# An earlier start for the attention, routing in smaller last batches, expert 0's weights split ahead, and a residual taken through PSUM

## The chip, the cores and the metric

One core of one Trainium2 chip runs the whole program. The metric is the time of one execution on the device in microseconds (us); the median of three runs is compared. The profiler adds a record of one execution, and all rows below come from that one.

## The reference

A small language-model tower over 4 sequences of 2048 tokens (8192 tokens, 256 channels), in fp32:

```python
h = tok_ref(x, mask, emb, pca, proj_w, proj_b, fus_w, fus_b, ln_g, ln_b)
h = h + attn_ref(layernorm(h), ...)      # linear attention, then a top-2 MoE
h = h + ffn_ref(layernorm(h), ...)       # soft MoE with 64 experts x 32 slots

# tok_ref: embedding, and a 3-wide window mean of a 20-number lookup
lengths = maximum(sum of the mask over the window, 1)
cont = (sum of masked pca over the window / lengths) @ proj_w + proj_b
fused = concat([emb[ids], cont]) @ fus_w + fus_b        # then a layer norm

# attention: 16 heads of 16, chunks of 64 tokens, a running state S, Z
q, k = phi(rope(x @ Wq + bq)), phi(rope(x @ Wk + bk)); v = x @ Wv + bv
S += k^T v;  Z += sum k;  out = sigmoid(x @ Wg + bg) * (q S / (q Z + 1e-6))
x1 = x + out @ Wo + bo

# moe: top 2 of 8 experts of width 1024, each with 1280 places
out[tok] += gate * (gelu(xf[tok] @ W1[e] + b1[e]) @ W2[e] + b2[e])

# ffn: soft routing
logits = x @ phi_w^T + phi_b             # 8192 x 2048
D, C = softmax over an expert's 32 slots, softmax over the 64 experts
y = C @ (tanh(layernorm(D^T x)) @ expert_w + expert_b)
```

## The kernel before

The 8192 tokens are 64 tiles of 128. One array, `res`, holds the residual of all of them in the core's memory throughout. The stages follow each other, each a block in which every engine has an instruction stream written out by hand with semaphores between them.

**Attention** (`attention_phase`, L137 to 840). It has a set-up and then 80 steps (`supersteps`, L246), of which step i works on five tiles at once: tile i is embedded and normalised (a), tile i-1 is normalised again (a1), tile i-2 gets q, k, v and gate (b), tile i-3 its state and numerator (c), tile i-4 its output product (d), and i-5 its router product (e). In the set-up SyncE (SP) loads everything; ids and mask are held broadcast to 128 partitions x 2048. VectorE (DVE) makes the one-hot rows (`one`) and the windowed rows (`win`, divided by `length` with a full-width reciprocal, L623, and a product on GpSimd (POOL), L538), which go to `feat_dram` and come back tile by tile (L316). DVE then writes the biases as hi and lo rows (L626 to L640) and splits the weights into an fp32r high part and a low part (L117 to L121). The bias rows of the token table are added by two late one-row loads, into `contT` and `mtab`. ScalarE (ACT) issues ten 1 MB DMAs that fill `xd_dram`, the table of tokens sorted by expert, with zeros, and GpSimd waits for those before step 0.

In a step TensorE (PE) does, in its order before: first half of the state (`kv`, L354), transposes of xa (tile b), of `att` (tile d) and of q (tile c), second half of the state, on odd steps the router logits of two tiles (L390), the q/k projection, the numerator (L409), the token product (L418, into PSUM bank `p_tok`), transposes of xr (L424), the v/gate projection, the output product, and, once per routing batch, the rank product (L442, also in `p_tok`, which therefore waits until ACT has read tile a from that bank). DVE does the rope (L713 to L721), the statistics, ph (L749), x1 (L755) and the routing's small operations; ACT does the scalings, exp, tanh and the high parts; GpSimd does the inverse roots (a power, L543), gain and shift (L584, L585), the residual addition (L591) and, from the moment a batch is ranked, two indirect scatters per step (L572), one tile each, for its two experts.

**Routing.** `ROUTED` lists the batches of tiles that are ranked together: seven of 8 tiles and two of 4. The stages LOGITS to SCATTER follow at fixed steps 5 to 11 after the batch's last tile. `srow`, the places for the scatters, has two buffers, so DVE's write of it (L829) waits until the scatters of the batch before last are done.

**Experts** (`expert_phase`, L865). Each expert's W1 and W2 (2 MB) are loaded, DVE makes the high part in four pieces (L1060, L1061), and GpSimd the low part (L1025). The first expert's four pieces come first of all in the stage; 40 blocks of 256 rows follow.

**Dispatch** (`dispatch_phase`). 8 groups of 8 tiles; each group's tiles are first completed in four pairs by a chain of stages, three steps per pair: fetch of both experts' rows (GpSimd, L1312), `residual` (DVE, four products with a running sum, L1364), statistics, 1/std, `normal` (ACT, L1283), transposes into `p_t` (PE, L1237), high and low parts. The first group's chain stands alone ahead of the loop; that of group g+1 runs beside the 16 steps of group g. A step of the loop makes logits of 128 tokens x 1024 slots (PE, L132), three passes over them on DVE (L1394, L1396, L1399), exp on ACT, a halving sum and a division on GpSimd (L1327, L1332), and adds up the slots (L1260). One reduction, L1403, closes each group. After it come the soft experts and the combination, which the change doesn't touch.

Of the kernel before, what the change touches and what calls it, by code (L numbers as in the profile page):

```python
# [19 lines left out]
P = 128  # L20
# [9 lines left out]
ROUTE = 8  # L30
ROUTED = [(8 * b, 8) for b in range(7)] + [(56, 4), (60, 4)]
# [105 lines left out]
def attention_phase(nc, io, feat_dram, xd_dram, yd_dram, res, gates, rows):  # L137
# [4 lines left out]
    with ExitStack() as ctx:  # L142
# [6 lines left out]
        raw = sb("raw", [P, DH, 4 * D])  # L149
        w_hi = sb("w_hi", [P, DH, 4 * D], F32R)  # L150
        w_lo = sb("w_lo", [P, DH, 4 * D], F32R)
        raw_o = sb("raw_o", [P, DH, D])
        wo_hi = sb("wo_hi", [P, DH, D], F32R)
        wo_lo = sb("wo_lo", [P, DH, D], F32R)
# [5 lines left out]
        bias = sb("bias", [P, 5 * D])  # L160
        bias_hl = sb("bias_hl", [P, 5 * D], F32R)
# [11 lines left out]
        fus = sb("fus", [P, 2 * DH, D])  # L173
        mtab = sb("mtab", [64, D])
        half = sb("half", [P, 1])
# [5 lines left out]
        mpad, opad = (room[:, (5 + k) * SEQ + 2 * k:(6 + k) * SEQ + 2 * k + 2] for k in range(2))  # L181
        zero = sb("zero", [P, D])
# [42 lines left out]
        srow = sb("srow", [P, 2, TOP, ROUTE], U32)  # L225
# [3 lines left out]
        loaded, loaded2 = sem("loaded"), sem("loaded2")  # L229
        tok_in, stored, cleared, filled = sem("tok_in"), sem("stored"), sem("cleared"), sem("filled")  # L230
        feat_made, summed, averaged = sem("feat_made"), sem("summed"), sem("averaged")
        su_pe, su_dve = sem("su_pe"), sem("su_dve")
        FILLED, SPLIT, TABLES, TURNED, MIXED, READY = range(1, 7)
# [8 lines left out]
        N_LOAD = 16  # L242
# [12 lines left out]
        LOGITS, CHOICE, SECOND, PICKED, RANKED, PLACED, GATES, SCATTER = 5, 6, 7, 8, 9, 10, 11, 11  # L255

        def batch_at(i, stage):
            for b, (t, n) in enumerate(ROUTED):
                if t + n + stage == i:
                    return b  # L260
            return None
# [8 lines left out]
        def ranked_until(i):  # L270

            return sum(t + n + PICKED <= i for t, n in ROUTED)

        @block.sync
        def _(sp):
# [3 lines left out]
            for b in range(BATCH):  # L279
                ld(ids[32 * b:32 * b + 32, :], io["x"][b:b + 1, :].broadcast_to([32, SEQ]), tok_in)  # L280
                ld(msk[32 * b:32 * b + 32, :], io["mask"][b:b + 1, :].broadcast_to([32, SEQ]), tok_in)
# [315 lines left out]
        def _(dve):  # L597
# [58 lines left out]
            def step(i, u):  # L656
# [15 lines left out]
                if has(c):  # L672
                    masked_state(0)
# [1176 lines left out]
```

## Time and profile before

| | |
|---|---|
| median of 3 runs | 2928.43 us (2927.92 to 2931.36) |
| the profiled execution's own time | 2932.36 us |
| its span, first to last instruction | 2930.6 us |
| mean granted TensorE clock | 0.922 of full speed |
| busy share PE, DVE, POOL, ACT | 87%, 71%, 52%, 40% |

The profiled execution is 3.9 us (0.13%) above the median and 1.8 us above its own span. By stage of the span: attention's set-up 0 to 76, its steps to about 808, the rest of the scatters to 848, a gap to 875, experts to 1352, tables of the soft routing to 1376, start of the dispatch to 1430, dispatch loop to about 2255, soft experts to 2345, combination to 2930. Busy shares are means over stages; what a change in one of them is worth is read in that stage from the wait that ends last. PE's clock is granted at one of two levels, 2.4 GHz (1.00) or 1.2 GHz (0.50), and the figure of a stretch is the mean.

### The profile page before, as it was taken

The numbers are of one execution on the slowest core, as the hardware profiler recorded it, in microseconds if no ns is written. First come the engines' busy times: TensorE is split into PE (matmuls) and PEld (weight loads), VectorE is DVE, ScalarE is ACT, GpSimd is POOL, SyncE is SP. The second block draws the span as 40 slices with busy tenths as digits, with TensorE's granted clock in tenths as the row PEclk, the third lists the DMA queues.
The fourth block names the chain that finished last, engine by engine and source line by source line (L and its number), as shares of the span: only waits on it lengthen the run. The fifth ranks groups of instructions, "written<-read, shape, count | busy, mean of one in ns | idle before, by whom it ended". The sixth has DMA issues, their size and how long they took to land. (4 is left out here: it accounts for less than half of the span.)

```text
span 2930.6 us, 43465 instructions
## 1 busy us (share of the span) xinstructions
PE 2563.0 (87%) x14839; PEld 2024.5 (69%) x14839; DVE 2086.3 (71%) x3542; ACT 1177.1 (40%) x2316; POOL 1517.8 (52%) x1629
## 2 busy tenths in 40 slices
PE   0799888988819999995599999999999589999999
PEld 0566666666619999995365555555555279999999
DVE  6576666666626665563599999999986567777775
ACT  0565555555404333331233333333332145555554
POOL 0555666666551222221567666766754135555556
PEclk9898888888859999997799999999999589999999
DMA  9000000000023222211223232323322854444441
GB/s 245 5 4 13 27 26 19 14 14 13 10 61 94 75 79 86 87 51 53 72 97 105 96 105 101 107 92 104 105 90 80 251 175 138 137 130 140 134 131 58
DMA packets 169005, 250.57 MB, mean 85 GB/s; under 512 B 33812, under 2 KB 83506, under 8 KB 168282
## 3 DMA queue, kind: packets, MB, share of 16 engines
q1 hardware_dynamic: 142904, 201.88, 21.0%
q0 software_dynamic: 15488, 35.49, 4.2%
q10 hardware_dynamic: 10402, 10.49, 1.1%
q8 instruction: 120, 1.97, 0.3%
q14 instruction: 91, 0.75, 0.1%
HBM read 141.04 MB, written 115.34 MB: 87 GB/s over the span
## 5 line engine op out<-in xcount | busy, mean ns | idle before, releaser
L1260 PE MATMUL disp_a<-disp_w,disp_xn 128*128 128x512 f32 x1024 | 461.6, 593 | 3.9 <-DVE slots_acc L1422 2.2
L1729 POOL TENSOR_TENSOR comb_c_lo<-comb_cc,comb_c_hi 128x512 fp32r<-128x512 f32 x256 | 330.2, 1293 | 252.2 <-ACT comb_c_hi L1706 240.0
L1297 ACT ACTIVATE disp_w<-disp_w 128x1024 f32<-128x1024 f32 x128 | 135.6, 1060 | 535.6 <-DVE disp_w L1399 535.6
L1260 PEld LDWEIGHTS disp_a<-disp_w,disp_xn 128*128 128x128 f32 x1024 | 193.4, 189 | 202.4 <-issue 181.7
L1682 PE MATMUL comb_y<-all_hi,comb_c_hi 128*128 128x256 f32 x1024 | 297.9, 291 | 4.2 <-POOL comb_c_lo L1729 4.2
L1682 PE MATMUL comb_y<-all_hi,comb_c_lo 128*128 128x256 f32 x1024 | 290.4, 284 | 0.0
L1682 PE MATMUL comb_y<-all_lo,comb_c_hi 128*128 128x256 f32 x1024 | 290.3, 283 | 0.0
L1327 POOL TENSOR_TENSOR disp_halves<-disp_w 128x512 f32<-128x512 f32 x128 | 165.4, 1292 | 197.4 <-ACT disp_w L1297 196.9
L1718 ACT ACTIVATE comb_e<-comb_l 128x512 f32<-128x512 f32 x256 | 153.0, 598 | 264.6 <-PE comb_l L1666 264.1
L132 PE MATMUL disp_l<-all_hi,disp_xT_hi 128*128 128x512 f32 x512 | 238.3, 465 | 16.1 <-ACT disp_lb L1299 15.9
L1332 POOL TENSOR_TENSOR disp_w<-disp_w,disp_ru 128x1024 f32<-128x1024 f32 x128 | 248.5, 1942 | 5.4 <-DVE disp_ru L1410 5.4
L1757 DVE TENSOR_TENSOR comb_s<-comb_s,comb_e 128x512 f32<-128x512 f32 x224 | 156.2, 697 | 110.4 <-ACT comb_e L1718 107.4
L1682 PEld LDWEIGHTS comb_y<-all_lo,comb_c_hi 128*128 128x128 f32 x1024 | 196.1, 191 | 12.6 <-issue 3.6
L132 PE MATMUL disp_l<-all_hi,disp_xT_lo 128*128 128x512 f32 x512 | 203.4, 397 | 0.0
L132 PE MATMUL disp_l<-all_lo,disp_xT_hi 128*128 128x512 f32 x512 | 203.2, 397 | 0.0
L1682 PEld LDWEIGHTS comb_y<-all_hi,comb_c_hi 128*128 128x128 f32 x1024 | 196.9, 192 | 8.6 <-POOL comb_c_lo L1729 4.7
L1682 PEld LDWEIGHTS comb_y<-all_hi,comb_c_lo 128*128 128x128 f32 x1024 | 196.9, 192 | 0.0
L1394 DVE TENSOR_REDUCE disp_mb<-disp_l 128x32 f32<-128x1024 f32 x128 | 154.2, 1204 | 45.0 <-PE disp_l L132 44.3
L132 PE MATMUL moe_ph<-moe_xT_hi,moe_w_hi 128*128 128x256 f32 x640 | 183.5, 287 | 0.0
L1312 POOL DMA_INDIRECT disp_yb<-scratch_expert_rows,all_rows x128 | 132.2, 1033 | 98.1 <-DVE all_res L1364 39.9
L1014 ACT ACTIVATE moe_hid<-moe_ph,moe_b 128x256 f32<-128x256 f32 x320 | 152.2, 476 | 74.2 <-PE moe_ph L132 72.9
L132 PE MATMUL moe_ph<-moe_xT_lo,moe_w_hi 128*128 128x256 f32 x640 | 180.2, 282 | 0.0
(261 smaller groups left out, 7237.0 us busy)
## 6 DMA issues: line engine op xcount, KB each, us to landing
scratch_logits<-disp_lb SPq DMA_DIRECT2D x128, 512.0 KB, 2.7
comb_lt<-scratch_logits SPq DMA_DIRECT2D x64, 1024.0 KB, 5.1
moe_raw<-L_attn_W SPq DMA_DIRECT2D x16, 1024.0 KB, 6.9
sexp_ew<-L_ffn_expert_w SPq DMA_DIRECT2D x64, 256.0 KB, 3.7
scratch_dispatched<-att_zero ACTq DMA_DIRECT2D x10, 1024.0 KB
moe_xrow<-scratch_dispatched SPq DMA_DIRECT2D x40, 256.0 KB, 4.4
scratch_expert_rows<-moe_y POOLq DMA_DIRECT2D x40, 256.0 KB, 3.0
out<-all_res SPq DMA_DIRECT2D x16, 512.0 KB, 7.0
```

The source lines that it names most:

```text
L132: mm = pe.matmul(out, lhs, rhs, start=first and i == 0, stop=last and i == n - 1)
L1014: act.activation(hid[:, m, :], p_h[m % 4][:, 0:R], ACT.Gelu, bias=b1[:, ep, m:m + 1]).then_inc(S["gelu"], 1)
L1260: mm = pe.matmul(p_a[bank % 3][:], xn[:, g % 2, 2 * m + a, h * (P + 1):h * (P + 1) + P], w[:, k % RING, a * QS:(a + 1) * QS], start=m == 0 ...
L1297: act.activation(w[:, k % RING], w[:, k % RING], ACT.Exp).then_inc(S["e"], 1)
L1312: pool.indirect_dma_start(yb[:, a, c, :], None, yd_dram, bass.IndirectOffsetOnAxis(ap=rows[:, c, 2 * n + a:2 * n + a + 1], axis=0), bounds ...
L1327: pool.tensor_tensor(halves[:, k % 2], v[:, :, 0:SOFT_P // 2], v[:, :, SOFT_P // 2:SOFT_P], ALU.add).then_inc(S["halved"], 1)
L1332: pool.tensor_tensor(v, v, ru[:, k % 2].rearrange("p (n a) -> p n a", a=1).broadcast_to([P, PE_N, SOFT_P]), ALU.mult).then_inc(S["d"], 1)
L1394: st.did(dve.tensor_reduce(mb[:], by_expert(l), X, ALU.max))
L1682: mm = pe.matmul(p_y[bank % 3][:, a * D:(a + 1) * D], lhs[:, k % WEIGHTS, cs], rhs[:, j, :], start=j == 0 and a == 0 and n == 0, stop=j == ...
L1718: act.activation(e[:, k % EXPS, :], p_l[k % 2][:], ACT.Exp).then_inc(S["e"], 1)
L1729: pool.tensor_tensor(c_lo[:, k % WEIGHTS, :], cc[:, k % WEIGHTS, :], c_hi[:, k % WEIGHTS, :].bitcast(F32), ALU.subtract).then_inc(S["clo"], 1)
L1757: ins = dve.tensor_tensor(p_s[c % 3][:], p_s[c % 3][:], e[:, k % EXPS, :], ALU.add)
```

## The change

1. Attention's set-up: the window's length is computed on a 64 x 130 tile (nine small loads of the mask on ACT's queue), written to `len_dram` and read back broadcast; the biases of the token table come in as small matmuls; ACT and GpSimd split the weights, DVE only writes the bias rows; PE waits for these at step 2 alone. The zero fill goes from ACT's queue ahead of the loop to SP's queue in steps 1 to 10. Loads stand in another order, with the rope tables last.
2. Attention's weights lie in the arrays of an expert's weights. At step 56 SP loads expert 0's weights into them, DVE splits them after its last step, and the expert stage begins with its weights made.
3. Routing: six batches of 8 and four of 4 tiles, the latter with shorter distances; the ranks go into `p_tr` instead of `p_tok`; `srow` has three buffers.
4. A new order of PE's work in a step: `kv` 0, transposes of att and q, q/k projection with `kv` 1 between its halves, and the transposes of xa of the next step's tile b at the end of the step. ACT does mn and ex ahead of the copy of xrT; DVE does xaT_lo ahead of the first masked state.
5. Dispatch: ACT writes the first expert's row times its gate into `p_t`, DVE adds the second in PSUM (two operations) and then the sum to `res` (two more). The stages of the chain stand one step later from `RSTD` on, `yb` and `halves` have other buffers, and PE's transposes wait for the next pair's residual, as both use `p_t`.

```diff
-ROUTED = [(8 * b, 8) for b in range(7)] + [(56, 4), (60, 4)]
+ROUTED = [(8 * b, 8) for b in range(6)] + [(4 * b, 4) for b in range(12, 16)]
...
+            t, n = ROUTED[b]
+            return t + n + ((5, 6, 7, 8, 9, 10, 11, 11) if n == ROUTE else (5, 6, 6, 7, 8, 8, 9, 9))[stage]
...
+                if 1 <= i <= N_SLOT // P // ZT:
+                    k = i - 1
+                    sp.dma_start(xd_dram[k * P * ZT:(k + 1) * P * ZT, :].rearrange("(a p) d -> p a d", a=ZT),
+                                 zero[:].rearrange("p (a d) -> p a d", a=1).broadcast_to([P, ZT, D])).then_inc(tab_in, 16)
+                if i == NT - 8:
+                    sp.wait_ge(w_low, 2 * DH + DH)
+                    sp.dma_start(next_raw[:, 0:DH * HID].rearrange("p (k n) -> p k n", k=DH),
+                                 io["W1"][0:1].rearrange("a (k p) n -> p (a k) n", p=P)).then_inc(loaded, 16)
...
-                    kv(c, (u - 3) % 4, 1)
+                if a == 2:
+                    pe.wait_ge(su_dve, BIASED)
+                    pe.wait_ge(w_low, 2 * DH + DH)
...
+                    split_product(pe, bank[:], halves[0:1], first=False, last=False)
+                    if between is not None:
+                        between()
+                    split_product(pe, bank[:], halves[1:2], first=False).then_inc(S[done], 1)
...
-                    wait(pe, S["norm1"], min(a + 1, NT))
-                    wait(pe, S["lcopy"], pairs_until(a))
-                    o, end = D + 2 * N_EXP, D + 2 * N_EXP + (n + 1) * N_EXP
+                    wait(pe, S["atT_lo"], min(max(d + 1, 0), NT))
+                    o, end = D, D + (n + 1) * N_EXP
...
+                if has(a - 1):
+                    n = a - 1
+                    pe.wait_ge(S["xa"], n + 1)
+                    wait(pe, S["xaT_lo"], n)
+                    wait(pe, S["xrT"], n - 3)
+                    for k in range(DH):
+                        mm = pe.transpose(p_xt[:, k * P:(k + 1) * P], xa[:, n % 2, k * P:(k + 1) * P], ident)
+                    mm.then_inc(S["xaT"], 1)
...
             act.wait_ge(loaded, N_LOADED)
+            for k in range(DH):
+                act.activation(raw[:, k, :], raw[:, k, :], ACT.Copy, scale=sc1[:, k:k + 1]).then_inc(w_high, 1)
+            act.copy(wo_hi, raw_o)
...
+                    if n < ROUTE:
+                        pool.wait_ge(S["xr"], min(t + SC + 1, NT))
...
+            dve.wait_ge(loaded, N_LOADED + 32)
+            for piece in range(2 * DH):
+                c = slice(piece * HID, (piece + 1) * HID)
+                split_weights(st, next_raw[:, c], next_raw[:, c], next_hi[:, c], next_lo[:, c], sc2[:, piece:piece + 1] if piece < DH else None)
...
-        FETCH, RESIDUAL, RSTD, NORMAL, TURN, HIGH, LOW = 0, 2, 3, 4, 6, 6, 7
+        FETCH, SCALE, RESIDUAL, RSTD, NORMAL, TURN, HIGH, LOW = 0, 2, 3, 4, 5, 7, 7, 8
...
+                if n >= MP and m < MP - 1:
+                    pe.wait_ge(S["h2"], 2 * (n + 2))
...
+            def scale(n):
+                act.wait_ge(S["gat"], 64 * (n + 1))
+                wait(act, S["xTlo"], n - 1 if n >= MP and n % MP > 0 else n)
+                for a in range(2):
+                    t = 2 * n + a
+                    act.activation(p_t[:, a * D:(a + 1) * D], yb0[:, a, :], ACT.Copy, scale=gates[:, 0, t:t + 1]).then_inc(S["scaled"], 1)
...
-                wait(pool, S["h2"], 2 * n)
+                wait(pool, S["h2"], 2 * (n - 1))
+                wait(pool, S["scaled"], 2 * n)
...
+                    st.did(dve.scalar_tensor_tensor(part, yb1[:, n % 2, a, :], gates[:, 1, t:t + 1], part, ALU.mult, ALU.add))
+                st.sync()
+                for a in range(2):
+                    t = 2 * n + a
+                    dve.tensor_tensor(res[:, t, :], res[:, t, :], p_t[:, a * D:(a + 1) * D], ALU.add).then_inc(S["h2"], 1)
```

## Rows read from the trace of the kernel before

**Rows 1.** DMA queues in 0 to 80 us: packets, MB, share of 16 engines.
```profile
q1 hardware_dynamic: 13480, 7.53, 44.6%
q10 hardware_dynamic: 10402, 10.49, 39.7%
```
**Rows 2.** Timeline of set-up: start us, us, engine, line, tiles, count, idle before.
```profile
14.12 1.23 DVE L613 CAST all_res<-all_res 128x2048 f32<-128x2048 int32 x1 [10.48 <-DMA all_res<-mask_BS_i]
...
30.42 12.95 DVE L623 RECIPROCAL all_res<-all_res 128x2048 f32<-128x2048 f32 x1
43.46 4.50 POOL L538 TENSOR_TENSOR all_res<-all_res 128x2048 f32<-128x2048 f32 x1 [42.88 <-DVE all_res L623]
...
44.75 3.88 DVE L627 CAST att_bias_hl<-att_bias 1x1280 fp32r<-1x1280 f32 x1
...
67.92 1.88 PE L336 MATMUL att_wo<-att_fus,att_embT 128*32 128x256 f32 x4 [6.41 <-DMA att_contT<-L_tok_proj_b]
...
76.62 0.24 POOL L548 TENSOR_SCALAR att_ve<-att_mv 128x1 f32<-128x1 f32 x1 [28.67 <-DVE att_mv L734]
```
**Rows 3.** Line L755 (x1 of each tile) in 70 to 820 us: durations, first and last start.
```profile
L755 DVE TENSOR_TENSOR att_x<-att_wo,att_xln x64: 412/418/426, 113.9 to 807.2; 128x256 f32<-128x256 f32 x64
```
**Rows 4.** Two stretches of attention's steps: us; busy us (count) per engine; PE clock; DMA.
```profile
100.00:273.00 173.00, 157.86 (x834) 118.29 (x833) 118.37 (x321) 99.83 (x262) 92.03 (x180) 0.88 0.02 6
300.00:745.00 445.00, 390.36 (x2033) 294.33 (x2033) 294.13 (x838) 234.90 (x628) 299.87 (x508) 0.86 0.06 18
```
**Rows 5.** Waits of 300 to 745 us: us in total, times, longest us.
```profile
PE att_kv L354 <- DVE att_ph L749: 28.0, 25, 2.2
PE att_tok L442 <- issue: 13.0, 5, 3.4
```
**Rows 6.** Timeline of GpSimd: one step from its first to the next first.
```profile
558.00 0.23 POOL L548 TENSOR_SCALAR att_ve<-att_mv 128x1 f32<-128x1 f32 x1
...
568.99 0.23 POOL L548 TENSOR_SCALAR att_ve<-att_mv 128x1 f32<-128x1 f32 x1
```
**Rows 7.** Timeline of 408 to 425 us: a tile's token product and, later, its xa.
```profile
408.36 0.70 PE L418 MATMUL att_tok<-att_mtab,att_feat 64*128 64x256 f32 x2
...
422.57 0.51 ACT L503 ACTIVATE att_xa<-att_xln,att_rr 128x256 f32<-128x256 f32 x1 [0.66 <-POOL att_rr L543]
```
**Rows 8.** Timeline after the last tile: its root on GpSimd, the last batch's places.
```profile
808.29 0.57 POOL L543 TENSOR_TENSOR att_rr<-att_ssq,att_half 128x1 f32<-128x1 f32 x1 [0.83 <-ACT att_junk L531]
...
836.40 0.17 DVE L829 CAST att_srow<-att_rowf 128x8 uint32<-128x8 f32 x1 [16.09 <-DMA scratch_dispatched<-att_xr,att_srow]
```
**Rows 9.** Line L572, the scatters, in 809.5 to 850 us.
```profile
L572 POOL DMA_INDIRECT scratch_dispatched<-att_xr,att_srow x30: 972/972/1036, 809.7 to 846.9; - x30
```
**Rows 10.** Timeline of the expert stage's start.
```profile
863.15 1.09 PE L953 MATMUL moe_px<-moe_ident,moe_xrow 128*128 128x128 f32 x4 [44.68 <-DMA moe_xrow<-scratch_dispatched]
...
866.58 7.76 POOL L1025 TENSOR_TENSOR moe_w_lo<-moe_raw,moe_w_hi 128x1024 fp32r<-128x1024 f32 x3 [0.63 <-DVE moe_w_hi L1061]
...
875.17 0.56 PE L132 MATMUL moe_ph<-moe_xT_hi,moe_w_hi 128*128 128x256 f32 x1
```
**Rows 11.** Groups of 1375 to 2200 us: busy us, mean ns; idle before, releaser.
```profile
L1297 ACT ACTIVATE disp_w<-disp_w 128x1024 f32<-128x1024 f32 x119 | 126.1, 1059 | 497.3 <-DVE disp_w L1399 497.3
...
L1364 DVE SCALAR_TENSOR_TENSOR all_res<-disp_yb,all_gates,all_res 128x256 f32<-128x256 f32 x128 | 124.4, 1012 | 38.6 <-DMA disp_yb<-scratch_expert_rows,all_rows 37.3
...
L1237 PE MATMUL disp_t<-disp_ident,disp_xn 128*128 128x128 f32 x128 | 21.2, 293 | 47.6 <-ACT disp_xn L1283 47.6
L1422 DVE TENSOR_TENSOR slots_acc<-disp_a,slots_acc 128x512 f32<-128x512 f32 x50 | 32.0, 682 | 0.0
```
**Rows 12.** Line L1364 at the start of the dispatch, 1376 to 1430 us.
```profile
L1364 DVE SCALAR_TENSOR_TENSOR all_res<-disp_yb,all_gates,all_res x16: 477/482/486, 1386.1 to 1421.7; 128x256 f32<-128x256 f32 x16
```
**Rows 13.** Line L1403, which closes a group, in 1720 to 1860 and 2150 to 2300.
```profile
L1403 DVE TENSOR_REDUCE all_smax<-disp_mq x2: 2044/2050/2057, 1737.5 to 1841.6; 128x256 f32<-128x1024 f32 x2
...
L1403 DVE TENSOR_REDUCE all_smax<-disp_mq x2: 1968/2012/2056, 2154.6 to 2254.4; 128x256 f32<-128x1024 f32 x2
```

More of the change, by code:

```diff
@@ L270, in ranked_until @@
         def ranked_until(i):
-            return sum(t + n + PICKED <= i for t, n in ROUTED)
+            return sum(step_of(b, PICKED) <= i for b in range(len(ROUTED)))
         @block.sync
@@ L362, in step @@
                     kv(c, (u - 3) % 4, 0)
-                if has(b):
-                    pe.wait_ge(S["xa"], b + 1)
-                    wait(pe, S["xaT_lo"], b)
-                    wait(pe, S["xrT"], b - 3)
-                    for k in range(DH):
-                        mm = pe.transpose(p_xt[:, k * P:(k + 1) * P], xa[:, (u - 2) % 2, k * P:(k + 1) * P], ident)
-                    mm.then_inc(S["xaT"], 1)
                 if has(d):
@@ L372, in step @@
                     wait(pe, S["atT_lo"], d)
+                    wait(pe, S["rread"], ranked_until(i - 2))
                     for k in range(DH):
@@ L516, in step @@
                     act.activation(ex[:], mn[:], ACT.Exp, scale=-1.0).then_inc(S["ex"], 1)
+                if has(e):
+                    act.wait_ge(S["xrT_ps"], e + 1)
+                    wait(act, S["logit"], e // 2)
+                    act.copy(xrT[:, (u - 5) % 2, :, :].rearrange("p k n -> p (k n)"), p_xt[:, 0:D]).then_inc(S["xrT"], 1)
+                if has(b):
                     act.wait_ge(S["vg"], b + 1)
@@ L536, in _ @@
             pst = Steps(pool, S["psteps"])
-            pool.wait_ge(summed, 1)
-            pool.tensor_tensor(win, win, length, ALU.mult).then_inc(averaged, 1)
+            for k in range(DH):
+                pool.wait_ge(w_high, DH + k + 1)
+                pool.tensor_tensor(w_lo[:, k, :], raw[:, k, :], w_hi[:, k, :].bitcast(F32), ALU.subtract).then_inc(w_low, 2)
+            pool.tensor_tensor(wo_lo, raw_o, wo_hi.bitcast(F32), ALU.subtract).then_inc(w_low, DH)
             pool.wait_ge(su_dve, READY)
-            pool.wait_ge(filled, 16 * (N_SLOT // P // 8 + 1))
             def rsqrt(out, src):
@@ L611, in _ @@
+            st.link(dve.reciprocal(inv[:], inv[:]))
+            dve.engine_nop().then_inc(su_dve, 1)
             dve.wait_ge(tok_in, N_TOK_IN)
             row, isb = cst[:, C_ROW:C_ROW + 1], cst[:, C_ISB:C_ISB + 1]
+            dve.tensor_scalar(one, ids, row, isb, ALU.is_equal, ALU.max).then_inc(feat_made, 1)
             st.did(dve.tensor_copy(mpad[:, 1:SEQ + 1], msk))
-            st.link(dve.tensor_scalar(one, ids, row, None, ALU.is_equal))
+            dve.wait_ge(feat_made, 1)
+            st.sync()
@@ L1032, in store @@
                 pool.sem_inc(S["y_free"], 1)
-            for piece in range(4):
-                low(0, 0, piece)
+            pool.sem_inc(S["w_part"], 4)
             def run(j):
@@ L1084, in out_rows @@
                                   b2[:, ep:ep + 1, :].broadcast_to([P, R // P, D]), ALU.add).then_inc(S["y_done"], 1)
-            for piece in range(4):
-                high(0, 0, piece)
+            dve.sem_inc(S["w_hi"], 4)
             s0 = st.n
```

290 lines of the change are left out of this document (150 added, 140 removed).

## The prediction, made before the changed kernel ran

> **What bounds the kernel now.** I read the busy shares by slice and the stage windows first: most of the span is PE at work, but the change touches only attention, the start of the experts and the dispatch, and each has a bound of its own. *Set-up:* nothing but DMA and DVE works. The queues took 84% of 16 engines over 80 us [rows 1], and beside them DVE's chain runs from the landing of ids and mask through a 12.95 us reciprocal and GpSimd's product to PE's first product and a 6.41 us wait for a one-row load; GpSimd, where the steps' chain begins, starts at 76.62 [rows 2]. *Steps:* x1 of the tiles starts at 113.93 for the first and 807.24 for the last, 11.0 us apart on average [rows 3]. PE is busy 157.9 of 173 and 390.4 of 445 us, but at clocks 0.88 and 0.86 [rows 4]: part of the busy time is work at the 1.2 GHz level, which the trace shows after idles of 1.4 to 3.4 us, before `kv` (waits for ph) and before the rank product (waits for `p_tok`) [rows 5]. Once scatters run, GpSimd is as tight: one step lasts from 558.00 to 568.99, nearly all filled [rows 6]. *Tail:* 30 scatters follow the last root at 808.29, to 847.8 [rows 8, 9]. *Experts' start:* PE stands 12.0 us between its first transposes and first product, while the weights are split [rows 10]. *Dispatch:* groups take 104.1 us with the chain beside them and 99.8 without [rows 13].
>
> **Set-up.** Taken off DVE: reciprocal 12.95 and the wait for the product; added: five small operations on 64 x 130, a store and a read back of the lengths (1 MB). Ids land at 14.12 [rows 2]; the lengths should be back about 24. The 10.5 MB of zeros leaves this stretch. Queue 1's 7.53 MB alone are 0.446 x 80 = 35.7 us of all engines [rows 1], 4.74 a MB; with 1 MB more for the lengths 40.4, and with the gaps of a start I take 45 for the landing of the last ropes (40 to 52). Behind it ACT scales and rounds the weights: a 128x1024 activation takes 1.06 [rows 11], four of them, a half one, a table load of about 1.3: 6.1. GpSimd's low parts stand in part beside that: 2.6 each for two pieces (7.76 for three, [rows 10]) and 1.3 for wo; the last ends about 57. Its queue holds step 0 behind them, so step 0's first GpSimd operation comes at 57.9 in place of 76.62. The token table needs no late load, so PE's 6.4 us wait is gone, and DVE's bias rows end by about 51, beside this. **-18.7** (-26 to -13). The lower gain is for a late landing, the higher if the zeros' absence speeds the loads.
>
> The zeros come back as ten 1 MB stores in steps 1 to 10, one a step ahead of the next feat load. At queue 10's price, 0.397 x 80 / 10.25 = 3.1 us a piece [rows 1], each fits into a step of about 10 us in which the DMA share is 0.02 [rows 4]. I cost it at nothing; without that cover each step would lose up to 3.1, 31 in all.
>
> The Trainium skill, SBUF - State Buffer, section Who interferes with whom, says that casts on VectorE in their two-port mode and GpSimd lock each other out for whole instructions. The row agrees: the bias cast took 3.88 beside GpSimd's 4.50 product [rows 2]. By that rule moving the split to ACT is sound, as it says that ACT waits for nobody.
>
> **Steps.** The new order fills two holes. The transposes of xa now stand at the step's end, so the first thing after `kv` 0 no longer waits for ACT's and DVE's parts, and `kv` 1 lies inside the projection; ph comes earlier, since ACT's mn and ex aren't behind the xrT copy. The waits for ph are 28.0 us in 445 and the rank wait 13.0 [rows 5], about 1.0 us a step. Up to step 19 no scatter runs. A step there takes about 10.6 us, with PE busy 9.65 of it at 0.88; all its work at full clock is some 8.6. I take half of what 0.6 to 1.3 a step in 16 steps can give: **-10** (0 to -20). From step 19 GpSimd's own work is 299.9 of 445 us by the group's rows [rows 4], but its step is a chain through ACT and back: of the 10.99 us [rows 6] only some 0.3 to 0.7 is slack, and the average of 11.35 over tiles 15 to 57 has about 0.65 more. The rank wait goes, which also delayed GpSimd, but PE still idles some, so the clock stays near 0.87: 41 steps x 0.32 = **-13** (0 to -29). The double issue of scatters in steps 61 to 63 is in the tail.
>
> The new wait: PE's transposes of xa(i-1) at the end of step i wait for ACT's xa, and all of step i+1 is queued behind. From the token product to xa it is 14.7 us now [rows 7]. The product lies some 5.5 us into a step by the durations ahead of it, the transposes at the end of the next one: 2T - 5.5 must be 14.7, T of 10.1. Steps are longer than that, so it costs nothing at T = 11 and stops the gain below 10.1.
>
> **Tail.** The last batch is placed two steps earlier and DVE's 16.09 us wait for `srow` [rows 8] goes with the third buffer. Pairs of scatters move into steps 61 to 66. A scatter takes 1.28 from start to start (37.1 / 29, [rows 9]). With 128 scatters as before, those issued in steps cost the same as in the tail, but they fill GpSimd's idle there (about 1 to 2 us a step in 61 to 66, where PE's queue still runs): the end at 808.29 + 24 + some 8 of lag, less the two batches' head start, about 10 earlier: **-10** (-17 to -3). DVE's split of expert 0 (ten passes over 128x1024, at most two 0.68 each by a 128x512 pass [rows 11]: 9 to 14 us) begins when the last places are made, about 820, and lies beside the scatters; if it came after them it would cost all of that.
>
> The same page's rule speaks against this: scatters' descriptors are written by GpSimd through the shared port, and DVE's two-port casts and scalings would lock it out for their own length, six of the ten passes, some 4 to 6 us in all. That is inside the range above; the 30 scatters stand at 0.972 with a longest of 1.036 [rows 9] beside DVE's small routing operations, which don't show it.
>
> **Experts' start.** With the weights made, PE goes from its transposes at 863.15 through ACT's cast and DVE's low part to the first product in some 1.7 us in place of 12.02 [rows 10]: **-10.3** (-11.5 to -8). SP's 2 MB load stands no longer ahead of the row loads; the raw buffer is also free earlier for expert 1.
>
> **Dispatch.** The four products average 1012 ns over 128, but 482 ns in the 16 at the start [rows 11, 12], so 1087 in the loop: (128 x 1012 - 16 x 482) / 112. A pair costs 4.35 there and 1.93 at the start. After: two operations with a PSUM operand and two of the same kind; half of a 512-wide one with one such operand is 0.34, and the start's 0.48 is the upper end [rows 11, 12]: 1.6 to 1.9, so DVE gets back 2.4 a pair. What PE can gain is what a group with the chain has over one without, 104.1 - 99.8 = 4.3 [rows 13], less its own four turns of 0.66 (21.2 / 32, [rows 11]): 1.7 a group, 11.8 in seven groups. **-9** (-12 to 0) in the loop. At the start, where the four pairs run one after the other, each gets two ACT activations of about 0.5: **+4** (+3 to +6). Net **-5**, rounded with the overlap of the fetches to **-6** (-10 to +6). The new waits: PE's turn waits for the next pair's residual on DVE, and its 12 logits products are queued behind it; there are three steps between pairs and DVE works at about a step's lag, so I cost it at nothing, and at up to 6 in the range.
>
> The skill's rule on ports says that a DVE operation with two SBUF inputs contends with GpSimd's reads and one with at most one does not; the rows agree (1087 beside GpSimd, 482 alone), and by it the two last additions, one operand in PSUM, are free of it as well.
>
> **Sum.** -18.7 - 10 - 13 - 10 - 10.3 - 6 = -68. The profiled span of 2930.6 becomes 2862.6; the median stood 2.2 below the span, so 2860.4, **2860**. Added straight the ends are -114 and -18; they won't fall together.
>
> **The rivals.**
> *Steps as before (0.20).* GpSimd's chain and the half clock keep the pace, and what PE gains stands before the next wait. For it: 10.99 a step on GpSimd [rows 6]. Then -45: 2883.
> *The order lifts the clock (0.12).* With both holes gone PE stays at 2.4 GHz, and GpSimd's slack goes too: -20 and -27 in the steps, -92: 2836. Against it: other waits of PE for ph stay.
> *Slower (0.06).* The loop from the token product to xa^T becomes the bound. 2T - 5.5 = loop; it eats the other -45 and 6 more if T is 11.0 + 51 / 63 = 11.8, which is a loop of 18.1 in place of 14.7 [rows 7], for example with xa's root behind GpSimd's scatters. At 12.5 a step it would be 2928.4 - 45 + 63 x 1.5 = 2978; a third of its chance lies nearer to no change than 0.2%.
> *The set-up stays (0.05).* If the landing of the last ropes stays at 60, as it would be if the small loads hold the queue, the gain there is 3, the sum -52: 2876.
>
> **How the numbers follow.** 2860 has 0.57, within 2842 to 2878; the range 2826 to 2890 takes in most of the first two rivals and leaves out some 0.17. A change of 0.2%, 5.9 us, is about what a measurement of this kernel can tell from none. Faster by more than that 0.94 (all but the slower rival), within it 0.02, slower 0.04.
>
> **What would show it.** GpSimd's first L548 at 58; x1 of tile 0 to 63 in 670 us in place of 693; no wait of PE for the rank product; PE's wait for xa small; last scatter about 10 us sooner after the last root; first expert product 1.7 us after the transposes; groups of 102.6 to 103 us in the dispatch; the DVE products near 0.45. It is wrong if PE's clock in the steps falls below 0.82, if PE waits on xa each step, or if the last load of the set-up lands after 52.

## The result and the profile after

The changed kernel takes 2891.83 us (median of 4 runs, 2887.23 to 2896.96), the kernel before 2929.89 beside it (2927.92 to 2934.59): a ratio of 0.9868, with a 95% interval of 0.9846 to 0.9890. It is 38 us faster. Forecast were 68 us, 2860 with a range to 2890, so the time lies outside the range, and the fault is in one stage. The profiled execution took 2896.96 us, with a span of 2895.3 and a clock of 0.919. By stage, from starts of the same instructions in both traces (us):

| stage, from and to | before | after | change | forecast |
|---|---|---|---|---|
| start to x1 of tile 0 | 113.9 | 96.4 | -17.5 | -18.7 |
| x1 of tile 0 to tile 15 | 159.2 | 154.2 | -5.0 | -10 |
| x1 of tile 15 to tile 63 | 534.1 | 561.2 | **+27.1** | **-13** |
| x1 of tile 63 to the last scatter's end | 40.6 | 27.2 | -13.4 | -10 |
| last scatter to the first expert product | 27.3 | 14.6 | -12.7 | -10.3 |
| experts and tables | 499.2 | 499.9 | +0.7 | 0 |
| start of the dispatch | 52.1 | 55.5 | +3.4 | +4 |
| dispatch loop, to the last reduction of maxima | 828.0 | 805.4 | -22.5 | -9 |
| from there to the first soft expert | 15.1 | 18.9 | +3.7 | 0 |
| the rest | 661.1 | 662.0 | +0.9 | 0 |
| span | 2930.6 | 2895.3 | -35.3 | -68 |

The forecasts for the dispatch, +4 and -9, stand in the sum rounded to -6.

The set-up, in the timeline (start, duration, engine, line; rows of before: [rows 2]):

```profile
17.13 0.39 PE L354 MATMUL att_tr<-att_cst,att_emb 32*128 32x32 f32 x2 [17.13 <-DMA att_projT<-L_tok_proj_b]
...
45.34 2.19 ACT L502 ACTIVATE first_raw<-first_raw,att_sc 128x1024 f32<-128x1024 f32 x2 [35.92 <-DMA att_rope<-rope]
...
49.13 6.47 POOL L584 TENSOR_TENSOR first_lo<-first_raw,first_hi 128x1024 fp32r<-128x1024 f32 x2 [48.55 <-ACT first_hi L506]
...
56.91 0.24 POOL L594 TENSOR_SCALAR att_ve<-att_mv 128x1 f32<-128x1 f32 x1
```

The last rope table landed at 45.3, which lets ScalarE scale the weights; GpSimd's low parts end ahead of its first step operation at 56.91, in place of 76.62. The steps tell another story. First x1 of all tiles, then two stretches (us; busy us and counts of PE, PEld, DVE, ACT, POOL; clock, DMA share, GB/s), then TensorE's waits in 300 to 745 us (total, times, longest); before: [rows 3 to 5].

```profile
L801 DVE TENSOR_TENSOR att_x<-att_wo,att_xln x64: 409/418/426, 96.4 to 811.8; 128x256 f32<-128x256 f32 x64
```

```profile
96.00:250.00 154.00, 141.16 (x769) 102.09 (x768) 105.82 (x295) 89.10 (x241) 87.56 (x165) 0.93 0.11 36
300.00:745.00 445.00, 408.17 (x1962) 292.12 (x1961) 282.37 (x834) 228.38 (x608) 299.64 (x490) 0.81 0.07 22
```

```profile
PE att_qk L408 <- DVE att_xaT_lo L720: 20.5, 31, 1.2
...
PE att_xt L483 <- ACT att_xrT L560: 11.8, 13, 1.5
...
PE att_kv L380 <- DVE att_ph L795: 4.5, 22, 0.2
```

The two holes that the new order was to fill are filled: the wait for ph fell from 28.0 us to 4.5, and the rank product waits no more. TensorE is busy 408 of 445 us where it was 390, with fewer products (1962 for 2033): the busy time is work at the lower clock, 0.81 for 0.86. A new wait of at most 1.2 us, 31 times and 20.5 us in all, stands ahead of the q/k product, where the kernel before has 4.8 us in seven waits. A step of 10 to 11 us now alternates with one of 13 to 14. By the starts of x1 and the granted clock between them, 20 of the 42 steps from tile 15 to 57 last over 12 us, 13.7 on average at a clock of 0.63, and the other 22 last 10.3 at 1.00; before it was 12 of 14.3 at 0.69 and 30 of 10.2 at 0.96. The loss is these eight more long steps. The timeline shows one fast step and then the slow one:

```profile
411.42 0.40 PE L132 MATMUL att_qk<-first_hi,att_xaT_hi 128*128 128x512 f32 x1
411.65 0.40 PE L132 MATMUL att_qk<-first_lo,att_xaT_hi 128*128 128x512 f32 x1
...
417.17 0.97 POOL L622 DMA_INDIRECT scratch_dispatched<-att_xr,att_srow  x1 [0.30 <-issue]
...
418.65 0.41 PE L483 MATMUL att_xt<-att_cst,att_xa 128*128 128x128 f32 x2
...
420.04 0.56 ACT L571 ACTIVATE att_n<-att_tok,att_nb,att_rs 128x256 f32<-128x256 f32 x1 [0.97 <-POOL att_nb L596]
...
420.90 0.36 ACT L515 CAST att_xaT_hi<-att_xt 128x256 fp32r<-128x256 f32 x1
...
421.29 0.42 DVE L720 TENSOR_TENSOR att_xaT_lo<-att_xt,att_xaT_hi 128x256 fp32r<-128x256 f32 x1 [1.75 <-ACT att_xaT_hi L515]
...
421.77 0.79 PE L408 MATMUL att_qk<-first_hi,att_ones_r 128*128 128x512 f32 x1 [1.19 <-DVE att_xaT_lo L720]
...
422.36 0.63 PE L132 MATMUL att_qk<-first_hi,att_xaT_hi 128*128 128x512 f32 x1
422.79 0.63 PE L132 MATMUL att_qk<-first_lo,att_xaT_hi 128*128 128x512 f32 x1
```

In the fast step a product starts every 0.23 us, the pace of 2.4 GHz. The transposes of xa are done by 419.1, but their copy xaT_hi is the next step's first instruction on ScalarE and stands behind `n` and the square of x1, and `n` waits for GpSimd, which has just issued its two scatters. VectorE's low part follows, and TensorE stands idle for 1.19 us. From then on products come every 0.43 us, the 1.2 GHz level, until 431.9. So the idle of 1.2 us is followed by ten of half speed:

```profile
408.10:421.60 13.50, 12.25 (x83) 9.32 (x81) 8.23 (x25) 8.30 (x24) 8.75 (x15) 1.00 0.05 18
421.60:431.80 10.20, 10.03 (x29) 6.67 (x30) 6.73 (x20) 3.85 (x9) 7.46 (x12) 0.50 0.06 20
```

The clock falls 18 times in 300 to 745 us in either trace, but stays down for 10.0 us on average in place of 7.2. Nine of the 18 falls after the change stand near an idle of 1.2 us ahead of the q/k product, and nine near one of 0.5, behind an idle of 0.4 to 1.5 us ahead of the transposes of xa, 2 to 3 us earlier. That GpSimd catches up in the slow step, so that the next is fast again, is my reading; e7 below bears on it.

The Trainium skill, TensorE: Matmul & The Clock Gate, section A second HAM failure mode: psum-queue depth-cycling, says that frequent short idles between groups of products are enough to make the clock go up and down between its levels. The trace agrees, with idles of 0.5 and 1.2 us ahead of the q/k product.

The tail, the experts' start and the dispatch (rows of before: [rows 9, 10, 13]): the scatters left after the last step; GpSimd's scatters and VectorE's split of expert 0's weights beside them; TensorE's first two steps of the expert stage; the reduction that closes a group, in two stretches; the two new operations on the gate's products; the end of the dispatch.

```profile
L622 POOL DMA_INDIRECT scratch_dispatched<-att_xr,att_srow x20: 967/971/1562, 810.2 to 838.0; - x20
```

```profile
831.76 1.56 POOL L622 DMA_INDIRECT scratch_dispatched<-att_xr,att_srow  x1 [0.31 <-DMA scratch_dispatched<-att_xr,att_srow]
832.39 0.69 DVE L120 CAST first_hi<-first_raw 128x1024 fp32r<-128x1024 f32 x1
...
851.15 1.94 PE L1003 MATMUL moe_px<-moe_ident,moe_xrow 128*128 128x128 f32 x8 [29.18 <-DMA moe_xrow<-scratch_dispatched]
...
853.64 0.58 PE L132 MATMUL moe_ph<-moe_xT_hi,first_hi 128*128 128x256 f32 x1 [0.55 <-DVE moe_xT_lo L1115]
```

```profile
L1466 DVE TENSOR_REDUCE all_smax<-disp_mq x2: 2053/2053/2053, 1708.5 to 1809.7; 128x256 f32<-128x1024 f32 x2
...
L1466 DVE TENSOR_REDUCE all_smax<-disp_mq x2: 1956/2008/2059, 2114.5 to 2214.4; 128x256 f32<-128x1024 f32 x2
```

```profile
L1334 ACT ACTIVATE disp_t<-disp_yb,all_gates 128x256 f32<-128x256 f32 x64 | 28.0, 473 | 24.3 <-DMA disp_yb<-scratch_expert_rows,all_rows 24.3
L1429 DVE SCALAR_TENSOR_TENSOR disp_t<-disp_yb,all_gates,disp_t 128x256 f32<-128x256 f32 x64 | 25.7, 447 | 24.6 <-ACT disp_t L1334 24.6
```

```profile
2217.66 1.28 POOL L1389 TENSOR_TENSOR disp_halves<-disp_w 128x512 f32<-128x512 f32 x1 [3.87 <-DVE disp_ru L1473]
...
2220.86 8.62 PE L1310 MATMUL disp_a<-disp_w,disp_xn 128*128 128x512 f32 x16 [2.98 <-POOL disp_w L1394]
```

Groups with the chain beside them take 101.2 us in place of 104.1, the one without 99.9 (before 99.8). The product with an operand in PSUM takes 447 ns, and the old form averaged 1012 [rows 11]. At the end GpSimd's halving waits 3.87 us for VectorE's reciprocal; e11 below tests whether the single buffer is why.

### The profile page after: what moved, and what is told of

Read it like the earlier page. It is cut to its first block and busy times, and to the rows that moved or that the text cites. A ratio compares the mean times of both kernels' runs of the same rounds, so it can differ in the third digit from the quotient of the medians.

```text
span 2895.3 us, 43659 instructions
## 1 busy us (share of the span) xinstructions
PE 2605.2 (90%) x14846; PEld 2039.1 (70%) x14846; DVE 2014.5 (70%) x3575; ACT 1206.9 (42%) x2386; POOL 1517.4 (52%) x1627
## 5 line engine op out<-in xcount | busy, mean ns | idle before, releaser
L1833 DVE TENSOR_TENSOR comb_cc<-comb_e,comb_s 128x512 f32<-128x512 f32 x256 | 172.2, 679 | 6.8 <-POOL comb_c_lo L1790 5.7
L1767 ACT CAST comb_c_hi<-comb_cc 128x512 fp32r<-128x512 f32 x256 | 157.0, 614 | 19.2 <-PE comb_y L1743 12.0
```

The lines of the kernel that those rows point to most:

```text
L1767: act.copy(c_hi[:, k % WEIGHTS, :], cc[:, k % WEIGHTS, :]).then_inc(S["chi"], 1)
L1833: dve.tensor_tensor(cc[:, k % WEIGHTS, :], e[:, k % EXPS, :], p_s[c % 3][:], ALU.mult).then_inc(S["c"], 1)
```

## The experiments

Theory A after reading the traces: the new order (part 4) makes the steps slower, through the queue place of xaT_hi, a short idle of TensorE and its clock. The rivals: the steps suffer from the other parts; GpSimd sets the pace whatever TensorE does; or the idle itself and the amount of work cost, not the clock. e7, e11 and e13 ran once; the others were timed beside the kernel before, whose median stood at 2929.1 to 2931.6.

**e1: part 4 undone, all else as changed.**

```diff
+                if has(b):        # ahead of att's transposes, as before
+                    pe.wait_ge(S["xa"], b + 1)
...
-                    project(0, p_qk, "qk", second_half)
+                second_half()
...
-                if has(a - 1):    # xa's transposes at the step's end
```

> The changed kernel with part 4 alone undone: TensorE's, ScalarE's and VectorE's order in a step as before, all else changed. In the changed kernel x1 of tile 0 to 63 takes 715.4 us, before 693.3. Theory A (the new order makes the steps slower: xa is transposed at the end of a step, but its copy to xaT_hi stands in ScalarE's queue behind `n`, which waits for GpSimd; TensorE then idles 1.2 us ahead of the q/k product and its clock falls for most of a step): 685 to 695 us for the 63 steps, about 2868 us in all, 20 to 30 below the changed kernel. Rival B (the steps are slower because of the other parts: zero fill in steps 1 to 10, rank product in p_tr, weights in another array): stays at 712 to 718 us, about 2892. Rival C (the order helps and hides another loss): above 725 us, over 2900.

2848.7 us, ratio 0.9725 (0.9709 to 0.9741). The 63 steps take 672.0 us, and the clock in 300 to 745 us is 0.87. So the new order costs 43 us in this kernel, more than the 20 to 30 of theory A, and everything else in the change gains 21 in the 63 steps (693.3 to 672.0): with the order of before, the change as a whole would have brought 80 us.

**e2: part 4 alone in the kernel before** (the same edits, the other way).

> The kernel before with part 4 alone. Theory A: the 63 steps take some 715 us in place of 693, in all about 2950 us, and TensorE's wait of the q/k product for VectorE's xaT_lo appears in place of the wait for ph. Rival B: no change or faster, 2900 to 2930. The rank wait (13 us in 445 before) stays here in both.

2951.1 us, ratio 1.0070 (1.0048 to 1.0093): slower by 22. The 63 steps take 711.0 in place of 693.3. The clock and the wait in 300 to 745 us:

```profile
300.00:745.00 445.00, 399.23 (x1939) 290.60 (x1940) 276.49 (x803) 225.34 (x601) 290.08 (x484) 0.82 0.05 18
```

```profile
PE att_qk L378 <- DVE att_xaT_lo L686: 24.2, 32, 1.6
```

Part 4 does harm of the same kind without the rest, though 22 us and not the 43 of e1, and rival B falls by both.

**e3: one instruction of ScalarE moved in the changed kernel.**

```diff
-                if has(b):        # the step's first instruction
-                    act.wait_ge(S["xaT"], b + 1)
...
+                if has(a1):       # ahead of n
+                    act.wait_ge(S["xaT"], a1 + 1)
+                    wait(act, S["vg"], a1)
+                    act.copy(xaT_hi[:].rearrange("p k n -> p (k n)"), p_xt[:, 0:D]).then_inc(S["xaT_hi"], 1)
                 if has(a):
```

> The changed kernel with one instruction of ScalarE moved: the copy of xaT_hi for the next step's q/k product stands at the end of the step ahead of `n` in place of at the next step's start. Theory A (that queue place is what lets TensorE idle before the q/k product): the wait of the q/k product for xaT_lo goes to near 0, the clock in the steps rises from 0.81 to above 0.88, the steps fall below 670 us, in all 2840 to 2860. Rival D (GpSimd's chain sets the pace, TensorE's idle only moves): the steps stay within 5 us of 715, and another wait of TensorE takes the place; ScalarE's `n` later by 0.4 a step makes it slower by up to 10.

2861.3 us, 31 below the changed kernel, ratio 0.9757 (0.9738 to 0.9776); 683.5 us for the 63 steps, above the 670 at most that theory A expected.

```profile
300.00:745.00 445.00, 383.82 (x2050) 286.37 (x2049) 303.74 (x881) 235.86 (x633) 303.34 (x512) 0.89 0.07 22
```

```profile
PE att_xt L483 <- ACT att_xrT L555: 40.0, 31, 3.6
PE att_num L440 <- DVE att_bd L711: 13.8, 13, 3.3
```

The wait for xaT_lo is gone, as are 31 of the 43 us of the new order's loss: the queue place of one 0.36 us copy. What is left is another of ScalarE's places: the copy of xrT, which the end-of-step transposes need, stands behind mn, and mn waits for the rope.

**e4: more work for TensorE.**

```diff
+                if has(b):
+                    wait(pe, S["rope_read"], b)
+                    for _ in range(4 if a >= 13 else 0):
+                        pe.matmul(p_qk[:], ones_r[:], bias_hl[:, 0:2 * D], start=True, stop=True, skip_group_check=True)
```

> The changed kernel with four more products of 128x512 (0.23 us each at full clock) ahead of the q/k product from step 13 on, whose results are overwritten at once. They fill most of the 1.2 us in which TensorE stood idle there. Theory A (the idle matters through the clock): slow steps of 13 to 14 us with 1.2 GHz stretches become rarer, the clock in the steps is above 0.9, the steps take 670 to 700 us although work was added, in all 2850 to 2880. Rival E (the idle itself or TensorE's amount of work is the cost, the clock falls whatever is done): 0.5 to 0.9 us more in each of 50 steps, 2915 to 2935.

2854.7 us, ratio 0.9746 (0.9730 to 0.9762).

```profile
300.00:745.00 445.00, 402.52 (x2230) 296.32 (x2228) 299.38 (x900) 238.04 (x640) 312.52 (x523) 0.96 0.07 22
```

Some 210 added products of 128x512, useless ones, make the changed kernel 37 us faster. The clock goes from 0.81 to 0.96: it falls eight times for 4.7 us on average in place of 18 times for 10.0. So what the idle cost came through the clock and not through its own length, and rival E falls.

**e5 and e9: which of the three orders fits which.** e5 has TensorE's order of before and leaves ScalarE's and VectorE's new; e9 gives VectorE its old one too.

```diff
 # e9, against e5
+                if has(c):
+                    masked_state(0)
                 if has(b):
                     dve.wait_ge(S["xaT_hi"], b + 1)
...
-                if has(c):
-                    masked_state(0)
```

> The changed kernel with TensorE's order of before alone; ScalarE keeps mn and ex ahead of the xrT copy and VectorE keeps xaT_lo ahead of the first masked state. e1, with all three orders of before, took 2848.7 us and 672 us for the 63 steps. If the place of the xa transposes in TensorE's order is the whole harm and the two other orders do what they are meant to (an earlier ph), TensorE's wait for ph falls from 35.5 us in 445 and the steps take 655 to 668 us, in all 2832 to 2845. If GpSimd's chain of about 10.7 us a step sets the pace, nothing moves: 670 to 675 us, 2846 to 2852. If the orders only fit together, it is slower than e1 by 5 or more.

> The changed kernel with TensorE's and VectorE's orders of before; ScalarE alone keeps mn and ex ahead of the xrT copy. e1 (all three of before) took 2848.7 us, e5 (TensorE's alone) 2900.3, with 40.2 us in 400 of TensorE waiting for VectorE's first masked state. If that wait came from VectorE's order, it is gone here and the time is e1's or less: 2838 to 2852. If ScalarE's order harms too (the xrT copy, on which TensorE's router product and next transposes wait, comes after mn, which waits for the rope), it stays above 2865.

e5: 2900.3 us (ratio 0.9904, 0.9880 to 0.9928), no better than the changed kernel; e9: 2848.7 (0.9712, 0.9686 to 0.9739), equal to e1. The wait that e5 has, in 300 to 700 us:

```profile
PE att_kv L380 <- DVE att_bd L709: 40.2, 34, 1.8
```

With xa transposed behind `kv` 0 again, xaT_lo comes late, and the masked state that stands behind it in VectorE's queue delays `kv` 1. So my theory that TensorE's order alone did the harm falls: TensorE's old order needs VectorE's old one beside it. VectorE's order undone alone was not run. ScalarE's new order alone is worth nothing (e9 against e1).

**e10: e3 with xrT ahead of mn again.**

> e3 with one more thing undone: ScalarE copies xrT ahead of mn and ex, as before. TensorE's order stays the new one. e3 took 2861.3 us, 683.5 for the 63 steps, with 40.0 us in 445 of TensorE's end-of-step transposes waiting for the xrT copy. If that wait is what was left in e3, it goes, the clock rises above 0.89 and the steps fall below e1's 672: 2835 to 2850. If GpSimd's chain is the floor, 672 to 680 us, 2850 to 2858. If the later mn costs as much as the wait gave, no change.

2855.0 us (ratio 0.9731, 0.9702 to 0.9760), runs from 2845 to 2867, so not told apart from e3. The wait for xrT is gone (0.8 us), and 45.3 us of waiting for ph stand in its place: the new order's two aims, an early xrT and an early ph, compete for ScalarE.

```profile
PE att_kv L380 <- DVE att_ph L793: 45.3, 31, 3.8
```

**e7 and e13: no scatters** (a count on their semaphores in their place, and the experts' table is not written), in the changed kernel and in e9.

> The changed kernel without its 256 scatters: the rows of the experts' table are not written, a count on their semaphores takes their place. If GpSimd's two scatters a step (2.7 us) are what makes `n` late and so xaT_hi and the q/k product, the steps from tile 15 on fall from 11.95 to 9.5 to 10.2 us each, the clock in 300 to 745 us rises above 0.9 and the 63 steps take below 640 us; the tail goes too, in all some 2790 to 2830. If the clock falls by TensorE's order alone, whatever GpSimd does, the steps keep their pairs of 9.8 and 14 us and only the tail's 27 us go: 2860 to 2870.

> e9 (TensorE's and VectorE's orders of before) without the 256 scatters, whose rows are then not written. The steps of tiles 15 to 57 stand at 10.8 to 11.0 us each in e1, e4, e8, e9 and e12, whatever the clock (0.87 to 0.96). If GpSimd with its scatters is that floor, they fall to 9.4 to 9.9 us here, the 63 steps to 600 to 625. If a loop through the engines or TensorE's waits for ph and its clock hold it, they stay above 10.3.

e7: 2824.2 us in one run, 655.7 for the 63 steps where 640 at most was expected, clock 0.92 in 300 to 680 us. The alternation is gone: from tile 11 to 52 tiles stand 9.0 to 10.6 us apart, but one in eight, as often as a routing batch comes, 14 to 15.5. The wait for xaT_lo is at most 0.5 us, so the late `n` was GpSimd's doing, through its scatters. e13: 2805.1, 634.8 for the steps, 10.2 us a step from tile 15 to 57 where e9 has 10.9: between the two expectations. GpSimd's scatters hold 0.7 us of the mean step; the first six take 9.3 (tiles 0 to 6 of e9), and what the rest of the distance is comes below.

**e8, e12, e14: what holds the steps at 10.9 us.** e1, e4, e8 and e9 stand at 10.9 to 11.0 us a step from tile 15 to 57 with clocks from 0.87 to 0.96. e8 is e1 with e4's products ahead of `kv` 0; e12 is e9 with the addition of x1 to `res` on VectorE; e14 is e12 with e8's products.

```diff
 # e12, against e9
-                    pool.tensor_tensor(r, r, x1[:, pp, :], ALU.add).then_inc(S["radd"], 1)
...
+                    dve.wait_ge(S["x1"], d + 1)
+                    dve.tensor_tensor(res[:, d, :], res[:, d, :], x1[:, pp, :], ALU.add).then_inc(S["radd"], 1)
```

> e1 (all orders of before) with four products of 128x512, overwritten at once, ahead of the first half of the state in each step from 13 on, where e1 waits 35.5 us in 445 for ph. If the clock is what that wait costs, the clock in the steps rises from 0.87 to 0.93 or more and the steps fall by 5 to 20 us from 672. If GpSimd's chain is the floor (10.7 us), at most 5 us: 667 to 672, 2843 to 2849. If the added work costs more than the clock gives, above 676.

> e9 (TensorE's and VectorE's orders of before, 2848.7 us, some 670 us for the 63 steps) with the addition of x1 to `res` (0.73 us of GpSimd a step) moved from GpSimd to VectorE behind x1. If GpSimd's chain of some 10.7 us a step is the floor once scatters run, as e4 and e8 hint (clock 0.96 and 0.94, no faster than e1), its step falls to some 10: 15 to 35 us less, 2815 to 2835. If TensorE's idles and clock set the pace, nothing: 2843 to 2853. If VectorE, 0.4 to 0.7 us longer in its step and ahead of xaT_lo and the masked state, becomes late for TensorE: slower than 2855.

> e12 (x1 added to `res` by VectorE) with e8's four overwritten products ahead of the first half of the state. Both suspects of the floor are then lowered at once: GpSimd's step by 0.73 us and the half clock. If each of them alone is covered by the other, the steps of tiles 15 to 57 fall from 10.8 us to 10.0 to 10.4 and the time to 2815 to 2832. If the floor is something else, 2838 to 2846 as in e12.

e8: 2850.7 us (0.9716, 0.9691 to 0.9741), clock 0.94, no gain on e1. e12: 2841.5 (0.9693, 0.9673 to 0.9713), 7 us below e9 where 15 to 35 were expected, 10.8 us a step. e14: 2842.8 (0.9689, 0.9649 to 0.9729), no more; the intervals of e9, e12 and e14 overlap.

The mean of 10.8 is not the length of a step. It mixes two kinds, told apart by the starts of x1 and the granted clock between them. Two steps of e12, and what TensorE did ahead of the fall:

```profile
348.60:360.03 11.43, 8.14 (x47) 6.04 (x47) 8.82 (x27) 6.30 (x18) 7.96 (x15) 1.00 0.11 37
360.03:373.81 13.78, 13.64 (x56) 10.27 (x56) 8.66 (x26) 6.50 (x17) 7.39 (x13) 0.63 0.06 21
```

```profile
360.17 0.73 PE L380 MATMUL att_kv<-att_v,att_ph 64*128 64x136 f32 x4 [2.15 <-DVE att_ph L790]
```

| tiles 15 to 57 | steps of up to 12 us: number, mean us, clock | longer ones |
|---|---|---|
| e1 | 33, 10.3, 0.95 | 9, 13.2, 0.69 |
| e8 (e1, more products) | 36, 10.5, 0.99 | 6, 13.2, 0.75 |
| e9 | 34, 10.3, 0.96 | 8, 13.4, 0.65 |
| e12 (e9, sum on VectorE) | 34, 10.1, 0.99 | 8, 13.7, 0.69 |
| e14 (e12, more products) | 37, 10.3, 1.00 | 5, 14.8, 0.71 |
| e13 (e9, no scatters) | 34, 9.6, 0.99 | 8, 12.8, 0.70 |

So 0.73 us taken off GpSimd's queue gave 0.2 in an ordinary step and left the long steps. The added products took away three long steps of nine or eight, but made the ordinary steps up to 0.2 longer, and in e14 the long steps 1.1. Without scatters an ordinary step is 9.6 us, near the 9.3 of the first ones. The long steps add 0.4 to 0.7 us to the mean in each. GpSimd's own work is thus not the floor as I had read it in [rows 6], and the clock still has a part. What makes TensorE wait so long in those few steps (2.15 us in the one shown), in each order, is open.

**e6 and e11: the dispatch.** e6 is the changed kernel with the dispatch of before; e11 the kernel before with one buffer for the halved sums.

```diff
 # e11
-        halves = sb("halves", [P, 2, PE_N, SOFT_P // 2])
+        halves = sb("halves", [P, PE_N, SOFT_P // 2])
...
-                wait(pool, S["r"], k - 1)
+                wait(pool, S["r"], k)
```

> The changed kernel with the dispatch of before. It prices part 5. By the traces the dispatch's seven groups take 705.5 us in place of 728.2 and the start and the end 3.4 and 3.7 us more: net -15.6, so this kernel is expected 13 to 18 us above the changed one, near 2907, with groups of 104.1 us and 15.1 us from the last reduction of maxima to the soft experts in place of 18.9. As predicted (net -6) it would be 2898.

> The kernel before with one buffer for the halved sums in the dispatch in place of two, as in the change, and nothing else. It prices that edit, which the prediction cost at nothing. If it is the cause of the longer end of the dispatch: 18 to 19 us from the last reduction of maxima to the first soft expert in place of 15.1, groups still of 104.1 us, in all some 3 to 4 us above before, 2932. If it costs inside the loop too (GpSimd's halving waits for VectorE's reciprocal), groups above 104.5. If the longer end has another cause: 15.1.

e6: 2915.7 us (0.9957, 0.9938 to 0.9975), 24 above the changed kernel by the medians, where 13 to 18 were expected; the runs of the two spread over 16 and 10 us. From the last table product to the first soft expert its trace has 895.6 us and the changed one 879.8, so the part is worth 15.8 in the stage. The rest of the 24 is not in this trace, for which e6 ran at its fastest (2906.0) and the changed kernel at its slowest (2897.0), and stays unexplained. e11: 2935.5 in one run; its two closings of a group stand 105.3 us apart in place of 104.1,

```profile
L1403 DVE TENSOR_REDUCE all_smax<-disp_mq x2: 2047/2047/2047, 1733.3 to 1838.6; 128x256 f32<-128x1024 f32 x2
```

and the soft experts begin 18.1 us after the last one in place of 15.1. In the kernel before, then, the single buffer makes the end 3.0 us longer and the loop 7. The 2 KB a partition that it saves are what `yb` takes more (6 KB in place of 4); whether both fit was not tried, nor the changed kernel with two buffers.

## Why the prediction missed

*Set-up, right.* Landing of the last ropes 45.3 (forecast 45), GpSimd's first step operation 56.9 (57.9), -17.5 us at the first x1 (-18.7). GpSimd's low parts took 6.47 for two pieces (forecast 5.2), beside VectorE's casts, and 1.25 for wo (1.3). The zero fill costs at most about 1 us: x1 of tiles 0 to 6 take 56.8 us in e1 and 57.8 in the changed kernel, which both have it, and 57.0 before. The first 16 tiles gained 5.0 us for 10; half of what 0.6 to 1.3 a step give in 16 steps is 4.8 to 10.4, and the prediction took the upper end.

*Steps, wrong, and this is the failed step.* I wrote that the order "fills two holes" for -23 together, that the new wait on xa at the step's end "costs nothing at T = 11", and that the clock "stays near 0.87". The steps from tile 15 on became 27 us longer, at a clock of 0.81. Both holes were filled. I worked out the loop to xa, for which TensorE never waits in those rows, and not the one behind it: xaT_hi, whose place in ScalarE's queue is behind `n`, and so behind GpSimd's scatters. The prediction itself had the warning, that idles of 1.4 to 3.4 us carry the clock down, and I priced the waits that go by their own length, never a new short wait by what follows it. The slower rival named the right stage and GpSimd's scatters, but the wrong wait (xa's root), and of its 0.8 us a step 0.36 came: 11.36 on average for 11.0, and 11.7 from tile 15 on. One of the signs named, a clock below 0.82, came true. Two errors partly cancel in the size: the new order cost 43 (e1), and the other parts' effect on the steps is -21, of which I had listed the rank product's wait alone. Whether the rest comes through the srow buffer or the routing's stages isn't shown, as they weren't tried one by one.

*GpSimd's chain as the floor, wrong.* I read the nearly full step of [rows 6] as a structure of 10.3 to 10.7 us. e12 took 0.73 off it, and an ordinary step lost 0.2. The mean of 11.35, which I priced as one kind of step, was 30 steps of 10.2 and 12 of 14.3. A full queue can be a consequence of the pace as well as its cause.

*Tail, right in kind.* -13.4 for -10: 18 scatters are left after the last root where 30 were, and VectorE's split was over at 834.3, ahead of the last one. *Experts' start, right in kind.* -12.7 for -10.3, outside its range of -11.5 to -8. From the transposes to the first product it is 2.5 us and not 1.7, since both blocks' eight transposes now stand ahead of it, and the row loads, no longer behind 2 MB of weights, gave some 3 more.

The Trainium skill, SBUF - State Buffer, section Who interferes with whom, would have VectorE's casts and scalings lock out the scatters' descriptor writing for their whole length, by the prediction's estimate 4 to 6 us in all. The rows agree in part: scatters took 1.56 beside a cast, but also 1.55 beside the subtraction that makes a low part, and others beside casts and scalings 0.97 to 1.15. The sum over the tail is 1.5 us, a quarter to a little over a third of the estimate.

*Dispatch, right in sign, mis-sized.* Forecast net -6, measured -22.5 + 3.4 + 3.7 = -15.4. The mis-sized term is the stall that could go, 1.7 a group. It took off 0.66 us a turn, the busy time of its four transposes, which start 0.11 us apart; a group with the chain is now only 101.2 - 99.9 = 1.3 us longer than one without, 0.33 a turn. So 2.9 a group went, where I took three quarters of 1.7. The start's +4 was right (+3.4, two activations of 473 ns a pair). The single `halves` buffer, which the prediction did not price, gives 3.0 of the +3.7 by e11; its 7 us in the loop there may be lost here too, which no run shows.

## What to carry to other kernels

Price a reordering by the queues of all engines that the moved work passes, not by TensorE's list alone: an early transpose is worth nothing if its copy still stands behind an instruction that waits for the slowest engine. Where a trace shows the clock falling after waits, a new wait costs what follows it: here 1.2 us led to about 10 us at half speed, and filling it with useless products made the kernel faster. A mean step time can be a mix of ordinary steps and a few long steps: look at both before naming a floor. Orders of several engines that were made to fit each other should be judged together: undoing TensorE's alone (e5) was as bad as the whole.

Of the kernels that keep their scatters, e12 (the change, with TensorE's and VectorE's orders of before, and x1 added by VectorE) has the lowest median, 2841.5 us, 3.1% below the kernel before and 50 us below the change as made; e14, at 2842.8, can't be told from it.

## What was not expected of the hardware

Ten microseconds at 1.2 GHz followed an idle of 1.19 us, in a stretch of which TensorE was busy 92%. In the first steps (96 to 250 us) waits of up to 0.5 us ahead of the same product, and seven of up to 1.4 us elsewhere, left the mean clock at 0.93. And 210 more products of 128x512 cost less than nothing: 37 us less in all.
